# One step of a cross attention with its order of work changed on five engines

### Which function is being tuned?

```python
def _L1_xattn_ref(x, context, Wq, Wk, Wv, Wk_ip, Wv_ip, Wk_ap, Wv_ap, Wo, bo, rel_k, rel_v, alpha, beta):
    H, D, TEXT, IMG, MAXREL = 16, 64, 77, 16, 16
    q = _heads(x @ Wq)
    k, v = _heads(ctx_t @ Wk), _heads(ctx_t @ Wv)
    sim = jnp.einsum('bihd,bjhd->bhij', q, k) * SCALE
    dist = jnp.clip(jnp.arange(TEXT)[None, :] - jnp.arange(nq)[:, None], -MAXREL, MAXREL) + MAXREL
    sim = sim + jnp.einsum('bihd,ijd->bhij', q, rel_k[dist]) * SCALE
    attn = jax.nn.softmax(sim, axis=-1)
    out = jnp.einsum('bhij,bjhd->bihd', attn, v) + jnp.einsum('bhij,ijd->bihd', attn, rel_v[dist])
    def stream(W_k, W_v, ctx):
        a = jax.nn.softmax(jnp.einsum('bihd,bjhd->bhij', q, _heads(ctx @ W_k)) * SCALE, axis=-1)
        return jnp.einsum('bhij,bjhd->bihd', a, _heads(ctx @ W_v))
    out = out + stream(Wk_ip, Wv_ip, ctx_i) * (jnp.tanh(alpha) + 1.0)
    out = out + stream(Wk_ap, Wv_ap, ctx_a) * (jnp.tanh(beta) + 1.0)
    return out.reshape(b, nq, INNER) @ Wo + bo
```

### What was edited?

On the tensor engine a step now makes score groups 0 and 1, one fill of values, the denominators of the previous pair, groups 2 and 3 with the other two fills of values, the first piece of the value product, groups 4 and 5 each with a third of the key fills, the small items, the turned maximum, the last third of the key fills, the spread maximum, and the second piece of the value product. Before, the small items stood ahead of the first piece, the second piece stood behind group 5 and ahead of the maxima, and the denominators stood last. On VectorE the small items and the long text work (`between`) stand behind group 5 and ahead of `query_maxima`. The exponentials of the text scores move from behind step 3 to the end of step 4 on ScalarE, the near and far sums are split over steps 5 and 6, and the products that they add up move from step 4 to step 5 on GpSimd. The arithmetic stays as it was.

```diff
-STEP_SCORES, STEP_MAX, STEP_SUB, STEP_EXP, STEP_SUM, STEP_PROB, STEP_FAR = 2, 3, 3, 3, 4, 4, 5
+STEP_SCORES, STEP_MAX, STEP_SUB, STEP_EXP, STEP_SUM, STEP_PROB, STEP_FAR, STEP_SUMS = 2, 3, 3, 4, 4, 4, 5, 6
...
-def late_fills(p):
-
-    return pair_values_of((p + 1) % HP)[2:] + (CONTEXT if p == HP - 2 else []) + pair_keys_of((p + 2) % HP)
+def key_fills(p):
+
+    keys = (CONTEXT if p == HP - 2 else []) + pair_keys_of((p + 2) % HP)
+    n = len(keys) // 3
+    return keys[:n], keys[n:2 * n], keys[2 * n:]
 
 
 def step_fills(p):
-    return pair_values_of((p + 1) % HP)[:2] + SMALL.get(p, []) + late_fills(p)
+
+    first, second, third = key_fills(p)
+    return pair_values_of((p + 1) % HP) + first + second + SMALL.get(p, []) + third
...
+                if item[1] == 0:
+                    pe.wait_ge(ctx_in, 64 * (b + 2))
...
-            def step(b, p, lead, main, fills):
+            def step(b, p, lead, main, small):
 
                 nb, np_ = (b, p + 1) if p + 1 < HP else (b + 1, 0)
-                values, late = pair_values_of(np_), late_fills(p)
-
-                def ahead(g):
-                    if lead:
-                        scores(nb, np_, g)
-
-                ahead(0)
-                ahead(1)
-                make(b, *[f for f in fills if f == values[0]])
-                ahead(2)
-                make(b, *[f for f in fills if f == values[1]])
-                ahead(3)
-                make(b, *[f for f in fills if f not in late and f not in values])
+                nq = nb * HP + np_
+                values, keys = pair_values_of(np_), key_fills(p)
+                if lead:
+                    scores(nb, np_, 0)
+                    scores(nb, np_, 1)
+                    make(b, values[0])
+                if is_real(nq - 2):
+                    denominators(nq - 2)
+                if lead:
+                    scores(nb, np_, 2)
+                    make(b, values[1])
+                    scores(nb, np_, 3)
+                    make(b, values[2])
                 if main:
                     attend(b, p, 0)
-                make(b, *[f for f in fills if f == values[2]])
-                ahead(4)
-                keys = [f for f in fills if f in late and f not in values]
                 if lead:
-                    make(b, *keys[:-2])
-                ahead(5)
+                    scores(nb, np_, 4)
+                    make(b, *keys[0])
+                    scores(nb, np_, 5)
+                    make(b, *keys[1])
+                make(b, *small)
+                if lead:
+                    turn_max(nq)
+                    make(b, *keys[2])
+                    spread_max(nq)
                 if main:
                     attend(b, p, 1)
-                if lead:
-                    make(b, keys[-2])
-                    turn_max(nb * HP + np_)
-                    make(b, keys[-1])
-                    spread_max(nb * HP + np_)
-                if main:
-                    denominators(b * HP + p)
...
-                if is_real(q - 1):
-                    invert_denominators(q - 1)
                 ahead(0)
                 weigh(0, 0)
                 ahead(1)
                 weigh(0, 1)
-                ahead(2)
-                keep(b, *[f for f in fills if f in values[:2]])
+                if lead:
+                    keep(b, values[0])
+                if is_real(q - 1):
+                    invert_denominators(q - 1)
+                ahead(2, values[1])
                 ahead(3)
-                keep(b, *[f for f in fills if f not in late and f not in values])
                 weigh(1, 0)
-                keep(b, *[f for f in fills if f == values[2]])
+                if lead:
+                    keep(b, values[2])
                 ahead(4)
                 weigh(1, 1)
-                keep(b, *keys[:-2])
-                ahead(5)
-                keep(b, *keys[-2:])
+                if lead:
+                    keep(b, *keys[0])
+                ahead(5, *keys[1])
+                keep(b, *small)
+                if p == STEP_EXP and main:
+                    text_exponentials(b)
+                if lead:
+                    keep(b, *keys[2])
+
+            def text_exponentials(b):
+
+                act.wait_ge(ti_sub, b + 1)
+                nc.scalar.activation(sti[:, :, :, :], sti[:, :, :, :], ACT.Exp).then_inc(ti_exp, 1)
...
+            def far_probs(b):
...
-            steps = {STEP_SCORES: text_scores, STEP_MAX: text_max, STEP_SUM: text_sum, STEP_FAR: far_sums}
-
-            def step(b, p, lead, main, fills):
+            steps = {STEP_SCORES: text_scores, STEP_MAX: text_max, STEP_SUM: text_sum, STEP_FAR: all_far_sum}
...
+                ahead(2)
+                lower(1, 0)
                 if is_real(q - 1):
                     normalise(q - 1, (p - 1) % HP)
-                ahead(2)
-                lower(1, 0)
                 ahead(3)
-                keep(b, *[f for f in fills if f not in outs])
                 lower(1, 1)
-                keep(b, *outs)
                 ahead(4)
                 ahead(5)
+                if main:
+                    between(b, p)
                 if lead:
                     query_maxima(nb * HP + np_)
 
+            def between(b, p):
+
+                later = is_real(b - 1)
+                if p == STEP_SUMS:
+                    far_sums(b)
+                keep(b, *SMALL.get(p, []))
+                if p == 0 and later:
+                    statistics(b - 1)
+                if p == 1:
+                    if later:
+                        finish(b - 1)
+                    residual(b)
+                if p in steps:
+                    steps[p](b)
```

More of the change, by code:

```diff
@@ L2016, in turn @@
                 if more:
-                    hold(sp, fill_ps, FILLS.done(b - 1, ("ct", 2)))
+                    hold(sp, fill_ps, max(FILLS.done(b - 1, ("ct", 2)), FILLS.done(b - 1, ("xt",)))
+                         if isinstance(b, int) else FILLS.done(b - 1, ("xt",)))
                     load_ctx(b + 1)
@@ L2263, in step @@
+                if lead:
+                    turn_max(nq)
+                    make(b, *keys[2])
+                    spread_max(nq)
                 if main:
                     attend(b, p, 1)
-                if lead:
-                    make(b, keys[-2])
-                    turn_max(nb * HP + np_)
-                    make(b, keys[-1])
-                    spread_max(nb * HP + np_)
-                if main:
-                    denominators(b * HP + p)
             def turn(b):
                 for p in range(HP):
-                    step(b, p, not isinstance(b, int) or b < B - 1 or p < HP - 1, True, step_fills(p))
+                    step(b, p, not isinstance(b, int) or b < B - 1 or p < HP - 1, True, SMALL.get(p, []))
@@ L2277, in _ @@
             make(-1, *[f for f in OF_NEXT if f not in step_fills(HP - 1) or f[0] == "tq"])
-            step(-1, HP - 1, True, False, pair_values_of(0) + pair_keys_of(1))
+            step(-1, HP - 1, True, False, [])
             cycles(pe, turn)
+            denominators(B * HP - 1)
             make(B, *OF_LAST)
@@ L2383, in ln_inverse_std, with step, ahead @@
                 nc.scalar.activation(rs[:, :], rs[:, :], ACT.Exp, scale=-0.5).then_inc(ln_rs, 1)
-            def step(b, p, lead, main, fills):
+            def step(b, p, lead, main, small):
                 q = b * HP + p
                 nb, np_ = (b, p + 1) if p + 1 < HP else (b + 1, 0)
-                late = late_fills(p)
-                def ahead(g):
+                values, keys = pair_values_of(np_), key_fills(p)
+                def ahead(g, *fills):
                     if lead:
                         keep_scores(nb, np_, g)
+                        keep(b, *fills)
                 def weigh(piece, o):
@@ L2397, in weigh @@
                         exponential(q, p, piece, o)
-                values = pair_values_of(np_)
-                keys = [f for f in fills if f in late and f not in values]
-                if is_real(q - 1):
-                    invert_denominators(q - 1)
                 ahead(0)
@@ L2421, in turn @@
                 for p in range(HP):
-                    step(b, p, not isinstance(b, int) or b < B - 1 or p < HP - 1, True, step_fills(p))
+                    step(b, p, not isinstance(b, int) or b < B - 1 or p < HP - 1, True, SMALL.get(p, []))
                     if p == 0 and is_real(b - 1):
                         ln_inverse_std(b - 1)
-                    if p == STEP_EXP:
-                        act.wait_ge(ti_sub, b + 1)
-                        nc.scalar.activation(sti[:, :, :, :], sti[:, :, :, :], ACT.Exp).then_inc(ti_exp, 1)
                 own.settle()
             keep(-1, *[f for f in OF_NEXT if f not in step_fills(HP - 1) or f[0] == "tq"])
-            step(-1, HP - 1, True, False, pair_values_of(0) + pair_keys_of(1))
+            step(-1, HP - 1, True, False, [])
             cycles(act, turn)
@@ L2497, in turn @@
                         text_probs(b)
```

(22 more changed lines are left out.)

### What does the profiler show before the change?

The page is one execution under the profiler, slowest core; times in us unless marked ns, Lnnn a source line. Parts: engine busy times, 40 slices in busy tenths (PEclk is TensorE's granted clock), DMA queues, the critical chain, the costliest instruction groups (busy, mean ns, idle before and its releaser), DMA issues. The chain is left out here.

```text
span 7396.9 us, 99822 instructions
## 1 busy us (share of the span) xinstructions
PE 5328.9 (72%) x32914; PEld 3644.1 (49%) x32914; DVE 4230.5 (57%) x5019; ACT 3291.1 (44%) x5357; POOL 2695.8 (36%) x1959
## 2 busy tenths in 40 slices
PE   6777899858000067888888788788887887885798
PEld 3443688747000054555455455545554554454576
DVE  7888444435989935555555555555555555554212
ACT  5554444411000025555555555555555555553234
POOL 4444000000005715555545554555455455543000
PEclk8888899979555589999899999999998999897899
DMA  0000000030000020000000000000000000000000
GB/s 15 9 9 7 19 9 11 16 92 0 0 0 2 0 67 23 15 24 11 20 20 24 10 20 20 16 18 19 21 11 24 15 24 10 20 14 18 12 9 14
DMA packets 255911, 127.00 MB, mean 17 GB/s; under 512 B 143609, under 2 KB 248529, under 8 KB 253265
## 3 DMA queue, kind: packets, MB, share of 16 engines
q1 hardware_dynamic: 255569, 122.27, 6.1%
HBM read 71.52 MB, written 50.72 MB: 17 GB/s over the span
## 5 line engine op out<-in xcount | busy, mean ns | idle before, releaser
L2466 POOL TENSOR_TENSOR cross_part<-cross_part,cross_sT 128x512 f32<-128x512 f32 (+2 forms) x1280 | 1351.8, 1058 | 979.6 <-ACT cross_sT L2371 899.3
L2531 DVE TENSOR_TENSOR cross_run<-cross_run,cross_ps_s 128x1024 f32<-128x1024 f32 x512 | 624.2, 1219 | 1155.6 <-ACT cross_sT L2363 1155.6
L2189 PE MATMUL cross_ps_s<-cross_qT,cross_kT 64*128 64x256 f32 x6144 | 908.4, 425 | 353.5 <-DVE cross_run L2531 172.6
L2548 DVE TENSOR_TENSOR cross_sT<-cross_sT,cross_ps_m 128x2048 f32<-128x2048 f32 (+1 forms) x512 | 884.1, 1748 | 34.6 <-PE cross_ps_m L2209 30.4
L2189 PEld LDWEIGHTS cross_ps_s<-cross_qT,cross_kT 64*128 64x128 f32 x6144 | 579.2, 199 | 604.8 <-issue 206.2
L2363 ACT ACTIVATE cross_sT<-cross_ps_s 128x1024 f32<-128x1024 f32 x768 | 788.0, 1026 | 122.5 <-PE cross_ps_s L2189 122.3
L2371 ACT ACTIVATE cross_sT<-cross_sT 128x2048 f32<-128x2048 f32 (+1 forms) x512 | 757.8, 1480 | 96.7 <-DVE cross_sT L2548 96.2
L2225 PE MATMUL cross_ps_u<-cross_sT,cross_v 128*64 128x256 f32 (+1 forms) x6144 | 783.1, 408 | 1.2 <-ACT cross_sT L2371 1.2
L1696 PE MATMUL dout_ps<-dout_w,delta_o 128*128 x512 | 63.6, 289 | 794.0 <-DMA dout_w<-in_delta_out_dram 782.6
L2466 POOL TENSOR_TENSOR cross_part<-cross_sT 128x512 f32<-128x512 f32 x256 | 326.8, 1276 | 805.3 <-ACT cross_sT L2371 792.7
L2225 PEld LDWEIGHTS cross_ps_u<-cross_sT,cross_v 128*64 128x64 f32 (+1 forms) x6144 | 446.6, 147 | 318.3 <-issue 106.2
(11 more groups left out here) (362 smaller groups left out, 9838.2 us busy)
## 6 DMA issues: line engine op xcount, KB each, us to landing
skew_rel_dram<-cross_skew SPq DMA_DIRECT2D x16, 1632.0 KB, 5.3
cross_cs<-in_ctx_dram SPq DMA_DIRECT2D x16, 704.0 KB
cross_skew<-skew_rel_dram SPq DMA_DIRECT2D x16, 616.0 KB, 4.7
skew_prob_dram<-cross_pcat SPq DMA_DIRECT2D x16, 616.0 KB, 5.5
ffn_w<-in_ffn_w_dram SPq DMA_DIRECT2D x32, 256.0 KB, 2.8
experts_w<-in_moe_w_dram SPq DMA_DIRECT2D x16, 256.0 KB, 3.0
dproj_wpad<-in_delta_w_dram SPq DMA_DIRECT2D x1, 3000.0 KB, 10.5
cross_pcat<-skew_prob_dram SPq DMA_DIRECT2D x16, 152.0 KB, 3.8
```

Of the source, the lines that this page charges most:

```text
L2189: mm = nc.tensor.matmul(ps_s[g % 2][:, o, i, :], kT[p % 2][rows, kt * P:(kt + 1) * P], qT[rows, p, :], start=True, stop=True)
L2466: nc.gpsimd.tensor_tensor(dst, left, right, ALU.add).then_inc(parted, 1)
L2531: nc.vector.tensor_tensor(run[:, :, :, :], best_yet, ps_s[g % 2][:, :, :, :], ALU.max).then_inc(peaked, 1)
L2548: nc.vector.tensor_tensor(tiles, tiles, bc(ps_m[:, o, :], 1, hi - lo), ALU.add).then_inc(shifted, 1)
```

### How fast was the old version?

| | |
|---|---|
| time, median of three | 7398.26 us (7397.85 to 7402.38) |
| the profiled execution | 7398.65 us, its span 7396.9 us |
| audio score matmuls, first and last start | 2728.2 and 6725.7 us: 16 turns, 249.8 us each |
| from 5000 to 6000 us | PE busy 812.67, DVE 551.29, ACT 565.45, POOL 522.55 us; granted clock 0.91 |
| whole span | PE 72%, DVE 57%, ACT 44%, POOL 36%; granted clock 0.864 |

### What did the forecast say?

The prediction took the tensor engine's order of work and waits to bound the cross attention stage: -22 us and +15 us make -7 us a turn, over 16 turns -110 us, so 7290 us, range 7170 to 7410.

### Faster or slower?

Slower: a run takes 5.4% more time than it did.

The changed kernel takes 7801.61 us (median of four, 7775.91 to 7810.99) against 7398.06 us before. The ratio is 1.0539, 95% interval 1.0513 to 1.0564: slower by 404 us. The profiled execution spans 7809.3 us, and the audio score matmuls now run from 2734.1 to 7127.3 us, 274.6 us a turn in place of 249.8. So 396 of the 412 us between the two spans (7809.3 and 7396.9) lie in this stage.

The account below looks back on a forecast made before the run.

Parts of the forecast that it names:

- the waits of the old kernel: Tensor engine in the cross attention stage: waits that go, together about -22 us a turn.
- the list of what comes in: Cross attention stage: new delays from VectorE's text work in steps 4, 6 and 0 to 2, together +15 us a turn.
- move 4 us of work later: Denominators on the tensor engine: made later, so their wait for the total, 3.5 us a turn, goes.
- higher clock from less idle time: Tensor engine: less idle before matmuls may keep the clock above 0.91; nothing was counted for it.
- the wait for the running maximum: Score groups on the tensor engine: 10.7 us a turn behind VectorE's text work and two subtractions; 10 us taken off.
- those for the text exponentials and the total: Tensor engine waits for text exponentials, 8.8 us, and for the total, 3.5 us: both go.
- the wait for the last maximum of a step (`best`): Tensor engine: 5.2 us a turn, about unchanged in sum; nil behind small items, near 2.6 us in steps 4 and 5.
- 11 us a turn for this work: VectorE text work delaying the negated maxima: +6 us in step 4 and +5 in steps 0 to 2.
- the 4 of the far sums: Step 6: far sums, two reductions of 1.43 us, stand ahead of the text transposes, +4 us a turn.
- The strongest way to the other side: Every step ends in a wait and small items queue behind VectorE's text work: +9 us a turn, 7430 us; slower 0.17.

### Why was the prediction wrong?

**What was forecast.** The stage runs 16 turns of eight steps, and each step works on one pair of heads. The prediction took the waits of the old kernel, about 22 us a turn of 16, as gone, put 15 us of new waits against them, and came to -110 us, 7290 us. The kernel took 7802 us, 404 us more than before.

**The main cause is one call on VectorE that the change moved, and the prediction never priced.** In each step VectorE multiplies the last pair's output, which lies in a PSUM bank, by the inverse of its softmax denominators. This product went from ahead of the running maximum of group 2 (the third of six groups of scores) to behind it and one subtraction. The tensor engine's value product (weights times values, in a first and a second piece) of the next pair writes the same bank, and may not start before the bank has been read. It now comes too late in 127 of 128 steps, and the tensor engine stands idle for 3.1 to 3.6 us in all but one of them (436.9 us in all). With that one call put back in the changed kernel, everything else as changed, the time was 7169.25 us, 3.1% under the kernel before. So the call costs 632 us of the 7802: the idle time ahead of the value product fell from 436.9 to 23.9 us, and its matmuls from 988.2 to 785.6 us.

**The failed step is the list of what comes in.** The prediction put +15 us a turn there, all of it for the text work, and nothing for the moved product, without a reason. The runs show 27.3 us of idle time a turn in its place (436.9 / 16), and 12.7 us a turn of longer matmuls (202.6 / 16). The prediction did move the head of the same chain: it had the denominators "move 4 us of work later" and booked a gain, since their own wait for GpSimd's total (3.5 us a turn) would end. It did end. But the denominators' matmuls are followed by their inverse on ScalarE, the product on VectorE, the bank free, the next value product. The prediction looked at what the moved work waits for, and not at what waits for it. The old kernel's list of waits could not show it, as the dependency cost nothing there. In one step of the old kernel the product ended at 4413.8 us and the first piece started at 4415.04, a slack of 1.3 us. It was 1.2 to 1.8 us in all steps 4 and 5, and 6 us or more in the other six:

```profile
4413.36 0.42 DVE L2553 TENSOR_TENSOR cross_oT<-cross_ps_u,cross_rden 128x256 f32<-128x256 f32 x1
...
4415.04 1.55 PE L2225 MATMUL cross_ps_u<-cross_sT,cross_v 128*64 128x256 f32 x6
```

**Two parts of the change ate that slack together, and a third hardly counts.** The small items, which stood between group 3 and the first piece in six of eight steps, went behind group 5, so nothing covered a late product any more. The product went behind 2.4 us of other VectorE work (1.22 and 1.21 us) and behind the copy that the first of these waits for. In the old order the late call alone cost 168 us, with the wait in 32 steps in place of 127: the small items covered the rest. The third part, the denominators behind two score groups and a fill, costs next to nothing with the call early: the product started 0.03 us after the inverse (4404.72 and 4404.75), and the first piece waited 0.17 us. With the call late the inverse was ready at 4575.3 us and the product started at 4578.58; there the inverse can have cost no more in this step than its own 0.8 us, which ScalarE spends ahead of the copy of group 2. No run has the denominators alone back in their old place.

The Trainium skill, "TensorE: Matmul & The Clock Gate", in its section "Architectural detail: the array is 16× 32×32, not 1× 128×128", says that the queues of ScalarE and VectorE are strictly first in, first out. By that rule a ready product can't pass a stalled maximum, and the trace agrees: VectorE sat idle for 2.80 us ahead of the maximum while the inverse was ready for the last 1.0 us of it (4575.3 to 4576.31).

**The clock made it half as bad again.** Behind a wait of 3.44 us the granted clock was 0.68 over the first piece of the value product in one step, so part of it ran at the lower level (1.2 GHz), and 1.00 in the next, for 5.36 and 3.67 us. The 202.6 us of matmul time that went with the wait are 0.49 of the 413.0 us of wait (436.9 - 23.9). The prediction hoped for a higher clock from less idle time; over 5000 to 6000 us it fell from 0.91 to 0.88, and rose to 0.92 with the call put back.

**The rest of the sum was nearly right.** In the changed kernel with the call put back, the wait for the running maximum is 3.3 us a turn (10.8 before, 10 taken off), those for the text exponentials and the total are gone (8.8 and 3.5), and the wait for the last maximum of a step (`best`) is 5.3 as before, in 33 waits of 2.6 us. Together -20 us against -22. New are 7.8 us a turn for the negated maxima and 5.3 for the text transposes that wait for the far sums: +13 against +15. Net -7, as forecast, though not term by term, so the match is partly luck. The kernel gained 14 a turn (7169 against 7396), since other waits ahead of the fills and the time of the score matmuls (908.4 to 846.0 us) fell too, which the prediction had not counted: even without the late product its 7290 us would have been 121 us too high.

**The text work ahead of the maxima was rightly a cost.** Put behind them, with the call early, it gave another 137 us (7169.25 to 7032.12), or 8.6 us a turn. The forecast had 11 us a turn for this work (the 15 without the 4 of the far sums, which the edit left in place). With the edit the wait for the negated maxima went from 124.2 to 0.8 us. In the changed kernel as it was, the same edit alone gave 173 us (one run). Taken in this order, the measured time splits into 7396 before, -364 for the rest of the new order (7032), +137 for the text work ahead of the maxima, and +632 for the late product. Taken the other way round, the late product costs 596 us (7628 against 7032) and the text work 173. The strongest way to the other side that the prediction named, the small items' exchanges queueing behind the text work for 7430 us, was not what happened: with the call early and the text work in its changed place the kernel stayed 3.1% faster than before.

**Open.** About 28 us of the 643 between the spans with the call late and early lie outside the value product's waits and matmuls, and are not assigned. What decides whether the clock falls behind a given wait is not shown.

### What carries over to other kernels?

When a change reorders a pipelined step, list for each moved instruction who waits for it, and above all who may reuse the buffer that it reads, and take the slack of that edge from the old timeline: a wait that costs nothing today stands in no list of waits. On an engine that works in program order, put the short instruction that frees a shared PSUM bank ahead of any instruction that may stall, not behind the long ones. And before a reordering is judged, put its parts back one at a time: here it held a gain of 4.9% and losses larger than that.

### What did the runs show of the hardware?

A wait of the same length is not always followed by the same clock. In the changed kernel 126 steps have a wait of 3.1 to 3.6 us ahead of the first piece of the value product. The 16 products behind it took 3.67 us in 19 of them, 5.0 to 5.4 us in 84 and 6.2 to 6.6 us in 23; in the three stretches shown the granted clock was 1.00, 0.68 and 0.55 behind the same 3.44 us. With the call put back the wait was down to 0.3 us or less in 127 of 128 steps, and in all of these they took 3.67 us. So such a wait costs between 1 and 1.9 times its length, (3.44 + 2.96) / 3.44 at most, and 1.5 times on average: (413.0 + 202.6) / 413.0.
